# Local attention: the queries' inverse root moved into the exponentials, the keys alone scaled on GpSimd, and a new order of work

## What was changed

In each layer, GpSimd scales only the keys' 8 heads. The queries keep their length: their root is handed to the exponential as its per-partition scale, and DVE multiplies the 8 negated row maxima by the same roots to get the bias (one small operation more for each tile). The mask's constant goes from -2.0e38 to -1.0e24. The statistics tile has four buffers instead of two. Q and K are projected and rotated in two separate pieces of a step, K of a tile one DVE step later than Q. A tile's pipeline is one step shorter, the order of pieces in a step changes on all engines (below; s-4 means the tile that is four behind), and each MLP starts two steps earlier while the first local layer starts one later.

```diff
...
-        self.stat = self.many("stat", 2, 64)
+        self.stat = self.many("stat", UNROLL, 64)
...
@@ -830,31 +851,44 @@
         n = s - 1
         if 0 <= n < T:
             k = T * l + n
+            pe.wait_ge(self.s_hc, k + 1)
+            pe.wait_ge(self.s_hr, k + 1)
+            after(pe, self.s_sq, 2 * (k - 1) + 1)
+            after(pe, self.s_r, 4 * (k - 1) + 2)
+            if n == 0:
+                self.take(pe, l, "qk")
+            self.project_h(pe, ps_qk[:, 0:INNER], n, 0).then_inc(self.s_qk, 1)
...
+            after(pe, self.s_sq, 2 * k)
             after(pe, self.s_r, 4 * k)
+            self.project_h(pe, ps_qk[:, INNER:], n, INNER).then_inc(self.s_qk, 1)
...
-            for i in range(2):
-                self.project_h(pe, ps_qk[:, 512 * i:512 * i + 512], n, 512 * i).then_inc(self.s_qk, 1)
...
+            act.activation(self.vx[b % 2][rows, :], ps_b[rows, :], ACT.Copy).then_inc(self.s_vx[u], 1)
+            act.activation(self.vt[n % UNROLL][:, :], ps_b[:, :], ACT.Copy).then_inc(self.s_vc, 1)
...
+            act.wait_ge(self.s_mx, 3 * k + 2)
+            after(act, self.s_et, k - 1)
+            for i in range(2 * LP):
+                e, pair = divmod(i, LP)
+                root = 48 + 2 * pair + e
+                act.activation(self.e[n % 2][:, P * i:P * i + P], ps_s[:, P * i:P * i + P], ACT.Exp, bias=stat[:, 24 + i:25 + i],
+                               scale=stat[:, root:root + 1], accum_out=stat[:, 8 + i:9 + i]).then_inc(self.s_e, 1)
...
-            act.wait_ge(self.s_mx, 2 * k + 1)
-            after(act, self.s_et, k - 1)
-            for i in range(2 * LP):
-                act.activation(self.e[n % 2][:, P * i:P * i + P], ps_s[:, P * i:P * i + P], ACT.Exp,
-                               bias=stat[:, i:i + 1], accum_out=stat[:, 8 + i:9 + i]).then_inc(self.s_e, 1)
...
-                act.activation(self.vx[b % 2][0:WIN, :], ps_b[0:WIN, :], ACT.Copy).then_inc(self.s_vx[1], 1)
...
-            act.activation(self.vx[b % 2][WIN:P, :], self.vt[n % UNROLL][WIN:P, :], ACT.Copy).then_inc(self.s_vx[0], 1)
...
+    def rotate(self, v, ps_qk, n, k, i):
+
+        nt, at, u = UPS * 2 * LD, slice(INNER * i, INNER * i + INNER), n % 2
+        qk, out1, out2 = (t[:, at].rearrange("p (h d) -> p h d", d=LD) for t in (ps_qk, self.rot[u], self.rot2))
+        lo = 2 * LD * u + LD * i
+        cos_, sin_ = self.rtab[:, lo:lo + LD], self.rtab[:, nt + lo:nt + lo + LD]
+        v.tensor_tensor(out1, qk, cos_.unsqueeze(1).broadcast_to([P, LH, LD]), ALU.mult).then_inc(self.s_r, 1)
+        swapped = qk.rearrange("p h (o d) -> p h o d", o=2)[:, :, ::-1, :]
+        v.tensor_tensor(out2.rearrange("p h (o d) -> p h o d", o=2), swapped,
+                        sin_.rearrange("p (o d) -> p o d", o=2).unsqueeze(1).broadcast_to([P, LH, 2, LD // 2]), ALU.mult)\
+            .then_inc(self.s_r, 1)
...
+            v.tensor_reduce(stat[:, 0:8], ps_s[:, :].rearrange("p (r k) -> p r k", k=P), AX_X, ALU.max, negate=True)\
+                .then_inc(self.s_mx, 1)
+            v.wait_ge(self.s_mx, 3 * k + 1)
+            v.wait_ge(self.s_n, 4 * k + 2)
+            v.tensor_tensor(stat[:, 24:32].rearrange("p (e r) -> p e r", e=2), stat[:, 0:8].rearrange("p (e r) -> p e r", e=2),
+                            stat[:, 48:56].rearrange("p (r e) -> p e r", e=2), ALU.mult).then_inc(self.s_mx, 1)
...
     def gpsimd(self, p, l, s):
         g = self.g
-        n = s - 3
-        if 0 <= n < T:
-            k, t = T * l + n, self.stat[n % 2]
+        n = s - 5
+        if 0 <= n < T:
+            k = T * l + n
+            p.wait_ge(self.s_mx, 3 * k + 3)
+            e3 = self.e[n % 2][:, :].rearrange("p (r k) -> p r k", k=P)
+            p.tensor_tensor(e3, e3, self.stat[n % UNROLL][:, 16:24].unsqueeze(2).broadcast_to([P, 8, P]), ALU.mult)\
+                .then_inc(self.s_en, 1)
+        n = s - 2
+        if 0 <= n < T:
+            k, t = T * l + n, self.stat[n % UNROLL]
             r = self.rot[n % 2][:, INNER:]
+            p.wait_ge(self.s_ss, k + 1)
+            p.tensor_scalar(t[:, 32:48], t[:, 32:48], 1e-24, None, ALU.max).then_inc(self.s_n, 1)
+            p.wait_ge(self.s_n, 4 * k + 1)
+            after(p, self.s_e, 8 * (k - 3))
+            p.tensor_tensor(t[:, 48:64], t[:, 32:48], g.neg_half.broadcast_to([P, 16]), ALU.pow).then_inc(self.s_n, 1)
             p.wait_ge(self.s_r, 4 * k + 4)
             p.tensor_tensor(r, r, self.rot2[:, INNER:], ALU.add).then_inc(self.s_n, 1)
-            p.wait_ge(self.s_ss, k + 1)
-            p.tensor_scalar(t[:, 32:48], t[:, 32:48], 1e-24, None, ALU.max).then_inc(self.s_n, 1)
-            p.wait_ge(self.s_n, 4 * k + 2)
-            p.tensor_tensor(t[:, 48:64], t[:, 32:48], g.neg_half.broadcast_to([P, 16]), ALU.pow).then_inc(self.s_n, 1)
+        n = s - 2
+        if 0 <= n < T:
+            k, t = T * l + n, self.stat[n % UNROLL]
             p.wait_ge(self.s_n, 4 * k + 3)
-            p.wait_ge(self.s_nq, k + 1)
-            r = self.rot[n % 2][:, :].rearrange("p (h d) -> p h d", d=LD)
-            p.tensor_tensor(r, r, t[:, 48:64].unsqueeze(2).broadcast_to([P, 16, LD]), ALU.mult).then_inc(self.s_n, 1)
-        n = s - 5
-        if 0 <= n < T:
-            k = T * l + n
-            p.wait_ge(self.s_mx, 2 * k + 2)
-            e3 = self.e[n % 2][:, :].rearrange("p (r k) -> p r k", k=P)
-            p.tensor_tensor(e3, e3, self.stat[n % 2][:, 16:24].unsqueeze(2).broadcast_to([P, 8, P]), ALU.mult)\
-                .then_inc(self.s_en, 1)
+            r = self.rot[n % 2][:, INNER:].rearrange("p (h d) -> p h d", d=LD)
+            p.tensor_tensor(r, r, t[:, 56:64].unsqueeze(2).broadcast_to([P, LH, LD]), ALU.mult).then_inc(self.s_n, 1)
...
-        for stage, l, later in ((cross, 0, 0), (local, 0, T + 2), (mlp, 0, T + 2), (local, 1, T + 4), (mlp, 1, T + 2),
+        for stage, l, later in ((cross, 0, 0), (local, 0, T + 3), (mlp, 0, T), (local, 1, T + 4), (mlp, 1, T),
...
```

More of the change, by code:

```diff
@@ L35 @@
 AWAY = -2.0e38
+LOCAL_AWAY = -1.0e24
 PADDED = -1.0e38
@@ L83, in constants @@
                 bad = np.ones((P, WIN), bool) if rel is None else (rel > 0) | (rel < -WIN)
-                m[:, u, slot] = np.where((x == w % 2)[:, None], np.where(bad, AWAY, 0), m[:, u, slot])
+                m[:, u, slot] = np.where((x == w % 2)[:, None], np.where(bad, LOCAL_AWAY, 0), m[:, u, slot])
     c16 = np.concatenate([np.eye(P, dtype=f), m.reshape(P, -1)], 1)
@@ L769, in sync @@
     def sync(self, sp, l, s):
-        if s == 0 and not l:
+        if s == -2 and not l:
             sp.wait_ge(self.s_z, 2)
-        n = s
+        n = s + 2
         if 0 <= n < T:
@@ L810, in tensor @@
         ps_qk, ps_t, ps_a, ps_b, ps_s = self.banks[l]
+        end = T * l + T
         if s == 0:
@@ L813, in tensor @@
             pe.wait_ge(self.s_wr, l + 1)
-        n = s - 5
+        n = s - 4
+        if 0 <= n < T:
+            k = T * l + n
+            after(pe, self.s_vc, k)
+            after(pe, self.s_oc, k - 2)
+            if n == 0:
+                self.take(pe, l, "b")
+            self.project_h(pe, ps_b[:, :], n, 1024).then_inc(self.s_v, 1)
+        n = s - 7
+        if 0 <= n < T:
+            k = T * l + n
+            pe.wait_ge(self.s_oc, k + 1)
+            after(pe, self.s_yc, k)
+            pe.wait_ge(self.s_hc, min(k + 7, end))
+            pe.wait_ge(self.s_hr, min(k + 7, end))
+            for pair in range(LP):
+                m = pe.matmul(ps_a[:, 0:D], self.oT[n % 2][:, P * pair:P * pair + P], g.lwo[:, D * pair:D * pair + D],
+                              start=(pair == 0), stop=(pair == LP - 1))
+            m.then_inc(self.s_y, 1)
+        n = s - 4
         if 0 <= n < T:
@@ L832, in tensor @@
             k = T * l + n
+            pe.wait_ge(self.s_hc, k + 1)
+            pe.wait_ge(self.s_hr, k + 1)
+            after(pe, self.s_sq, 2 * (k - 1) + 1)
+            after(pe, self.s_r, 4 * (k - 1) + 2)
+            if n == 0:
+                self.take(pe, l, "qk")
+            self.project_h(pe, ps_qk[:, 0:INNER], n, 0).then_inc(self.s_qk, 1)
+        n = s - 3
+        if 0 <= n < T:
+            k = T * l + n
+            pe.wait_ge(self.s_n, 4 * k + 4)
+            pe.wait_ge(self.s_nq, k + 1)
+            after(pe, self.s_ec, k - 2)
+            after(pe, self.s_qc, k)
+            after(pe, self.s_kc, k)
+            if n == 0:
+                self.take(pe, l, "t")
+            for i in range(2 * LP):
+                m = pe.transpose(ps_t[:, P * i:P * i + P], self.rot[n % 2][:, P * i:P * i + P], g.ident)
+            m.then_inc(self.s_t, 1)
+        n = s
+        if 0 <= n < T:
+            k = T * l + n
             pe.wait_ge(self.s_d[n % UNROLL], landed(k))
@@ L835, in tensor @@
             after(pe, self.s_hr, k)
-            after(pe, self.s_yc, k - 7)
+            after(pe, self.s_yc, k - 6)
             if n == 0:
@@ L855, in tensor @@
                 pe.wait_ge(self.s_vx[1], k // 2 + 1)
-            after(pe, self.s_oc, k)
```

(159 more changed lines are left out.)

26 lines of the change are left out of this document (removed).

## The computation

```python
h = shift_token(x)
q, k, v = jnp.split(h @ wqkv, 3, axis=-1)          # to 8 heads of 64
q = l2norm(q) * qs;  k = l2norm(k) * ksc            # the scales are ones
q, k = rotary_xpos(q, k)
...
bq = q.reshape(b, h, w, WINDOW, d) * QK_SCALE
bk, bv = look_around(bk), look_around(bv)           # the window before and the own
sim = jnp.einsum('bhwid,bhwjd->bhwij', bq, bk)
mask = (i < j) | (i > j + WINDOW) | (j == -1)
sim = jnp.where(mask, -jnp.finfo(sim.dtype).max, sim)
attn = jax.nn.softmax(sim, axis=-1)
out = jnp.einsum('bhwij,bhwjd->bhwid', attn, bv)
x = x + out @ wo
```

## Baseline

| what | value |
|---|---|
| time, median of 3 runs | 1317.49 us (1314.54 to 1318.94) |
| the profiled execution's own time | 1315.28 us, its span 1313.5 us |
| TensorE busy | 1142.4 us (87%) |
| VectorE (DVE) busy | 1020.3 us (78%) |
| ScalarE (ACT) busy | 913.0 us (70%) |
| GpSimd (POOL) busy | 886.1 us (67%) |
| mean granted TensorE clock | 0.962 |

### One profiled run, no edit

How to read it: one execution, slowest core, us unless ns; L and a number is a source line. 1 busy time by engine, 2 the same in 40 slices (tenths; PEclk the granted TensorE clock), 3 DMA queues, 4 the chain that set the end, 5 groups by cost and what they waited for, 6 DMA issues and landing times.

```text
span 1313.5 us, 34022 instructions
## 1 busy us (share of the span) xinstructions
PE 1142.4 (87%) x11792; PEld 967.6 (74%) x11792; DVE 1020.3 (78%) x2334; ACT 913.0 (70%) x2541; POOL 886.1 (67%) x1108
## 2 busy tenths in 40 slices
PE   5388886799999988886999999979979999999997
PEld 3277764577777768885777777769867777999997
DVE  2699986788888866677888888848878887588887
ACT  1399983787777875455887777755578888666664
POOL 0688865999999983229999999943376764333442
PEclk8699997999999998997999999999989999899999
DMA  6100000000000000210011000001100000000000
GB/s 173 53 9 2 1 2 9 9 10 10 10 9 9 12 2 19 62 26 10 10 26 58 10 9 15 2 7 30 24 1 1 2 1 1 6 13 13 14 12 15
DMA packets 59417, 23.34 MB, mean 18 GB/s; under 512 B 49093, under 2 KB 57202, under 8 KB 59250
## 3 DMA queue, kind: packets, MB, share of 16 engines
q1 hardware_dynamic: 55296, 19.22, 6.0%
q10 hardware_dynamic: 3954, 1.96, 0.6%
HBM read 10.68 MB, written 2.10 MB: 10 GB/s over the span
## 4 chain that ended last, share of the span: by engine, by line
PE 36%; ACT 20%; DVE 19%; issue 12%; POOL 10%; ACTq 1%; DMA 1%; SPq 1%; DVEq 0%; POOLq 0%
ACT a_e L932 11%; PE m_ps_h L1275 7%; PE m_ps_y L1287 7%; DVE a_rot L1037 6%; DVE a_rot L1039 3%; PE x_ps_t L495 3%; PE a_ps_t L847 3%; ACT a_sq L939 2%; ACT x_khm L552 2%; DVE a_stat L995 2%; POOL a_stat L1063 2%; PE f_ps_y L1132 2%; POOL a_e L1073 2%; PE f_ps_g L1143 2%; PE x_ps_s L452 2%
## 5 line engine op out<-in xcount | busy, mean ns | idle before, releaser
L1063 POOL TENSOR_TENSOR a_stat<-a_stat,small 128x16 f32<-128x16 f32 x64 | 187.7, 2934 | 5.3
L932 ACT ACTIVATE a_e<-a_ps_s,a_stat 128x128 f32<-128x128 f32 x512 | 180.2, 379 | 3.2 <-DVE a_stat L995 2.4
L1073 POOL TENSOR_TENSOR a_e<-a_e,a_stat 128x1024 f32<-128x1024 f32 x64 | 121.5, 1898 | 20.0 <-DVE a_stat L1024 20.0
L1067 POOL TENSOR_TENSOR a_rot<-a_rot,a_stat 128x1024 f32<-128x1024 f32 x64 | 121.9, 1904 | 5.2 <-DVE a_rot L1013 0.3
L932 ACT ACTIVATION_READ_ACCUMULATOR a_e<-a_ps_s,a_stat 128x1 f32 x512 | 111.5, 218 | 0.0
L1037 DVE TENSOR_TENSOR a_rot<-a_ps_qk,a_rtab 128x512 f32<-128x512 f32 x128 | 87.8, 686 | 28.3 <-ACT a_sq L939 27.8
L925 ACT ACTIVATE a_eT<-a_ps_t 128x1024 f32<-128x1024 f32 x64 | 65.5, 1024 | 59.7 <-PE a_ps_t L847 57.1
L1059 POOL TENSOR_TENSOR a_rot<-a_rot 128x512 f32<-128x512 f32 x64 | 82.1, 1283 | 36.2 <-DVE a_rot L1039 34.3
L1173 ACT ACTIVATE f_gl<-f_ps_g,vec 128x128 f32<-128x128 f32 (+1 forms) x192 | 55.9, 361 | 62.7 <-PE f_ps_g L1143 62.7
L1275 PE MATMUL m_ps_h<-m_hT,w 128*128 128x128 f32 x768 | 95.1, 281 | 0.0
L1287 PE MATMUL m_ps_y<-w,m_up 128*128 128x128 f32 x768 | 91.1, 275 | 1.5 <-DVE m_yw L1322 1.5
(11 more groups left out here) (168 smaller groups left out, 3726.3 us busy)
## 6 DMA issues: line engine op xcount, KB each, us to landing
a_h<-y SPq DMA_DIRECT2D x64, 32.0 KB
f_h<-y SPq DMA_DIRECT2D x64, 32.0 KB
out_dram<-x SPq DMA_DIRECT2D x32, 64.0 KB, 1.5
a_h<-y SPq DMA_DIRECT2D x64, 31.8 KB
f_h<-y SPq DMA_DIRECT2D x64, 31.8 KB
wqkv<-in_L_ffn_wqkv_dram SPq DMA_DIRECT2D x2, 768.0 KB, 4.8
w<-in_L_ffn_w_dram SPq DMA_DIRECT2D x2, 768.0 KB, 5.2
c_ctx2T<-in_ctxT_dram SPq DMA_DIRECT2D x2, 512.0 KB, 3.2
```

Of the source, the lines that this page charges most:

```text
L932: act.activation(self.e[n % 2][:, P * i:P * i + P], ps_s[:, P * i:P * i + P], ACT.Exp, bias=stat[:, i:i + 1], accum_out=stat[:, 8 + i:9 + ...
L1063: p.tensor_tensor(t[:, 48:64], t[:, 32:48], g.neg_half.broadcast_to([P, 16]), ALU.pow).then_inc(self.s_n, 1)
L1067: p.tensor_tensor(r, r, t[:, 48:64].unsqueeze(2).broadcast_to([P, 16, LD]), ALU.mult).then_inc(self.s_n, 1)
L1073: p.tensor_tensor(e3, e3, self.stat[n % 2][:, 16:24].unsqueeze(2).broadcast_to([P, 8, P]), ALU.mult)\
```

## A guess before measuring

It took GpSimd as the busiest engine before and TensorE as the bound after, at 7.70 + 0.2 = 7.9 us a tile. 1317.5 - 43 (64 x 0.67) - 8 (layer ends) = 1266.5 us; range 1242 to 1294.

## Measured

New time over old: 0.9651, so faster.

The changed kernel took 1269.92 us (median of 4, 1268.83 to 1270.45) against 1316.39 us: a ratio of 0.9651, 95% interval [0.9637, 0.9665], so 3.5% faster. Its profiled execution spans 1268.6 us.

The account below looks back on a forecast made before the run.

Parts of the forecast that it names:

- That GpSimd bounded the kernel before: Steady part of both local layers: GpSimd is the busiest engine, 230.32 of 240 us, about 8.22 us a tile.
- the waits between engines in the present step: Waits in the old step also count; the new order gives most hand-overs a step's slack, leaving 0.2 us a tile.
- That TensorE would set 7.9 us a tile: Steady step after the change: TensorE becomes the bound, 7.70 us of work plus 0.2 for remaining waits.
- That ScalarE would stay near 6.6 us: ScalarE's work a tile in the steady step after the change: near 6.6 us, as before.
- That GpSimd would need 7.27 us: GpSimd's work a tile after the change: 8.22 us less about 0.95 from halving the 1904 ns scaling.
- VectorE's 7.36 us: VectorE's work a tile after the change: 200.44 / 28 plus 0.20 us for one operation on 8 columns.
- The sum: Whole kernel: 64 tiles x 0.67 us gives 43 us, plus 8 us at the layers' ends, taken from 1317.5 us.
- the edges of the layers: Ends of each layer: the shorter pipeline and the MLPs' earlier start save 8 us for both together.
- The way to the other side: One hand-over in the new step loops with single PSUM banks: 8.8 us a tile, 1332 us; chance of slower 0.08.

## Review

### Why the prediction was right, and which terms of it were off

**The main cause.** The change pays because it does two things at once, and neither pays alone. In the old order a loop over eight exponentials, the square behind them, four rotations and the maxima set 8.57 us a tile; GpSimd, 96% busy, stood just under it. With the new arithmetic in the old order the kernel took 1367.4 us (9.43 us a tile), against 1315.2 before. With GpSimd relieved there and nothing lengthened it took 1308.3 us and the same 17.14 us for two tiles. With the new order and the old scaling, where GpSimd scales the queries too, it took 1311.7 us, since GpSimd's work then set 8.65 us. With both it took 1269.9 us and 7.87 us a tile. The new order puts Q's square ahead of the exponentials on ScalarE and lets K's rotation use the square of the step before, behind the maxima on VectorE, so the loop is open; the halved scaling brings GpSimd's work down to about TensorE's (7.69 and 7.72 us busy a tile). Which of the moved pieces opens the loop was not tested piece by piece.

**That GpSimd bounded the kernel before: half right.** The prediction argued from the largest busy time: GpSimd, relieved of 0.95 us, would hand the limit to TensorE. The relief alone moved the steady period by nothing. What it named in passing, the waits between engines in the present step, was the actual limit; GpSimd was only the next one.

**That TensorE would set 7.9 us a tile: right in size, in part by luck.** It forecast TensorE's 7.70 us plus 0.2 for waits; measured were 7.87 us, with TensorE busy for 221.78 of 226 us (7.72 us a tile) and alone in the chain of waits. Waits are not what fills the rest: between 250 and 450 us the trace has one of TensorE, of 0.2 us. And TensorE is not shown to be the only limit: the prediction left GpSimd 0.6 us of slack a tile, and GpSimd had no wait at all in that stretch. With the correction products of the projections left out, TensorE's busy time fell to 7.06 us, yet a tile still took 7.77 us and the kernel 1264.5 us. With VectorE's sum moved away from GpSimd's scaling as well, GpSimd's work shrank and it was 7.45 us and 1244.1 us.

**That ScalarE would stay near 6.6 us: wrong.** It is 209.89 / 226 x 7.87 = 7.31 us. An exponential with a second per-partition operand, the scale beside the bias, takes 478 ns in place of 379, eight times a tile. The Trainium skill ("ScalarE: Activation LUTs", section "What ACT_TABLE_LOAD costs") says that each [128,1] pointer operand adds about 93 ns. The traces agree: an exponential is 99 ns longer in the changed kernel and 83 ns longer with the new arithmetic in the old order (462 ns), and there all eight, up to the square behind them, take 3.50 us in place of 2.76, which is 92 ns each. In the old order, where the exponentials are in the loop, that is 0.74 of the 0.86 us that a tile became longer with the new arithmetic. What it costs in the new order, where ScalarE is not in the chain of waits, was not measured by itself.

**That GpSimd would need 7.27 us: wrong, 7.69 (220.95 / 226 x 7.87).** The halved scaling took 1402 ns and not 950. It is 1043 ns where VectorE is not in its sum of Q's halves, both inputs in SBUF, and about 1.45 us where that sum is under way: the sum ran from 298.80 to 299.49 us, the scaling began at 298.94, so they overlap by 0.55 us, and the scaling is 0.41 us longer than alone. With VectorE's sum moved to another place in its order, the scaling fell to 1.05 us and GpSimd's own sum, which VectorE's sum now met, grew by 0.37 us. The Trainium skill ("SBUF — State Buffer", section "Who interferes with whom") says that a DVE instruction with two SBUF inputs contends with a GpSimd instruction that reads SBUF. The traces agree for GpSimd's wide operations: VectorE's product of 8 columns took 0.17 us alone and 1.08 us when it started inside a GpSimd scaling. They do not for its power of 16 columns, which reads SBUF too: in the kernel before, VectorE's sum ran inside it (291.62 us, the power from 290.10 us) and took 0.68 us.

**VectorE's 7.36 us: right, 211.68 / 226 x 7.87 = 7.37.** The new product takes 0.17 us against 0.20 taken for it.

**The sum: a step gained more than forecast, the whole less.** A step was to gain 0.67 us and gained 0.70. That times 64 was to give 43 us, and the edges of the layers 8. Between the first and last exponential of the layers it is 20.4 + 18.3 = 38.7 us, and 6.2 us elsewhere. A layer has 31 steps between its 32 tiles and not 32, the eight exponentials of its last tile are some 0.7 us longer, and the first steps gain less or lose: the first two tiles of the second layer start their exponentials 9.86 us apart, and 8.53 before. The total of 44.9 us in the profiles is 6 below the 51 forecast. The time, 1269.9 us, lies 4 above 1266.

**The way to the other side** was a loop through single PSUM banks of 8.8 us. In the changed kernel the trace shows none, but it is close: with one VectorE sum of 0.68 us moved by a few places, a loop through the bank of the values set 8.33 us and 1293.3 us.

### What to carry to other kernels

An engine that is 96% busy may still not be the limit: follow the chain of waits in one steady step, and ask of each saturated engine whether it appears there. When a loop and an engine's work stand within a few per cent of each other, removing either alone brings nearly nothing, so the two have to be changed together and judged together. When the order on an in-order engine is changed, look first at which pieces hand a single buffer back; here 0.6 us of delay there cost more than the 0.4 us of contention that it removed.

### What the runs showed of the hardware that was not expected

- A per-partition scale beside a per-partition bias lengthens a 128x128 exponential from 379 to 478 ns (462 in the old order).
- A VectorE operation with both inputs in SBUF and a GpSimd operation on wide SBUF tiles hold each other up: GpSimd's 128x512 scaling takes 1043 ns apart and 1442 ns (median of the changed kernel) where it starts inside VectorE's sum; VectorE's 128x8 product takes 0.17 us apart and 1.08 us when it starts inside a GpSimd scaling. GpSimd's power of 16 columns, 2926 ns long, does not do this: in the kernel before, VectorE's sum ran inside it in 0.68 us.
